# A dynamic convolution on eight cores: no zero products in the opening, kernels mixed between products, VectorE merging two chunks, x_hi ahead of w_hi, weights in 4 KB runs

## The diff under test

- The 48 zero products and their tile go; keep_awake(14) becomes keep_awake(12).
- Block 1 is mixed in pieces on TensorE: kernel 0, the row of block 1, kernel 1, two products of chunk 0, the top of block 1, kernel 2, two more products, two with w_lo, kernel 3. The products of chunk 1 with block 0 come ahead of those with block 1. kdiag is made ahead of the first mixing step of block 0 on VectorE.
- x_hi of chunk 1 is made ahead of w_hi of block 1. For image 1, w_hi and w_lo move behind x_hi and x_lo of its first chunk (chunk 7).
- Chunks 5 and 6: ScalarE adds the bias to x in the ring, and VectorE then merges PSUM, scaled, into the ring; neither y nor GpSimd takes part. Two groups of statistics of image 2 move from the end of image 0 into image 1.
- The weights lie in memory as [partition, block, half, kernel, 256], so that each of the eight loads has one run of 4 KB in each partition where it had four of 1 KB.

```diff
         xlo = sb("x_lo", [P, 2, CT, COLS], f16)
         y = sb("y", [P, 2, CT, COLS])
-        w = sb("weight", [P, CT, KERNELS, CT, P])
+        w = sb("weight", [P, CT, 2, KERNELS, HALF * P])
         mix = sb("mixed_weight", [P, CT, CT, P])
         whi = sb("w_hi", [P, 2, CT, CT, P], f16)
         pa = sb("params", [P, n_par])
         ones = sb("ones", [P, P])
-        zeros = sb("zeros", [P, P], f16)
         bst = sb("chunk_stats", [P, 2, CT, CHUNKS, 6])
         SQ = 32
...
             return mix_p[:, :].rearrange("p (t c) -> p t c", t=CT) if o == 1 else mix[:, o]
+        def kernel_part(o, k, tiles):
+            return w[:, o, :, k] if tiles == whole else w[:, o, tiles.start // HALF, k]
+        def mixed_part(o, tiles):
+            if tiles == whole:
+                return mix[:, o].rearrange("p (h t) c -> p h (t c)", h=2)
+            return mix[:, o, tiles].rearrange("p t c -> p (t c)")
+        def halves_of(k):
+            return w[:, :, :, k].rearrange("p o h c -> p (o h) c")
+        def mixed_halves():
+            return mix[:, :].rearrange("p o (h t) c -> p (o h) (t c)", h=2)
         def flat(tile):
...
+        MERGED = [CHUNKS - 2, CHUNKS - 1]
+        PLAIN = [f for f in range(LAST) if f not in MERGED]
+        def place(f):
+            return PLAIN.index(f)
         TAIL = [(t, 0, COLS) for t in range(CT - 1)] + [(CT - 1, 0, COLS // 2), (CT - 1, COLS // 2, COLS)]
...
             sp.dma_start(pa[:, early_par:], par[:, early_par:]).then_inc(params_in, 16)
             for j in range(2 * CT):
-                o, tiles = j // 2, slice(j % 2 * HALF, (j % 2 + 1) * HALF)
-                sp.dma_start(w[:, o, :, tiles], wt[:, o, :, tiles]).then_inc(weight_in[j], 16)
+                sp.dma_start(w[:, j // 2, j % 2], wt[:, j // 2, j % 2]).then_inc(weight_in[j], 16)
             for f in range(CHUNKS, RING):
                 load(f)
             for f in range(LAST):
-                sp.wait_ge(add_done, CT * (f + 1))
+                if f in MERGED:
+                    sp.wait_ge(merge_done, CT * (MERGED.index(f) + 1))
+                else:
+                    sp.wait_ge(add_done, CT * (place(f) + 1))
                 sp.dma_start(out_d[f // CHUNKS, :, :, pixels(f)], ring(f)).then_inc(chunk_out[f % RING], 16)
                 if f + RING < TOTAL:
...
                 act.wait_ge(mm_done, k + 1)
-                if f >= 2:
-                    act.wait_ge(add_done, CT * (f - 2) + t + 1)
-                nc.scalar.activation(y[:, f % 2, t], acc[k % BANKS][:, 0:COLS], ACT.Identity, bias=obias[:, t:t + 1],
+                if place(f) >= 2:
+                    act.wait_ge(add_done, CT * (place(f) - 2) + t + 1)
+                nc.scalar.activation(y[:, place(f) % 2, t], acc[k % BANKS][:, 0:COLS], ACT.Identity, bias=obias[:, t:t + 1],
                                      scale=oscale[:, f // CHUNKS % 2, t:t + 1]).then_inc(evac_done, 1)
...
                 act.wait_ge(weight_in[2 * o], 16)
                 act.wait_ge(weight_in[2 * o + 1], 16)
-                nc.scalar.activation(mix[:, o, tiles], w[:, o, 0, tiles], ACT.Copy,
+                nc.scalar.activation(mixed_part(o, tiles), kernel_part(o, 0, tiles), ACT.Copy,
                                      scale=ez[:, 0:1]).then_inc(first_mix0_ready, 1)
...
             first_hi(0, 3)
             first_whi(0, rear)
-            first_whi(1, whole)
             for t in range(CT):
                 first_hi(1, t)
+            first_whi(1, whole)
             absolute_sum(4)
             first_mix0(3, whole)
...
             for f in range(TOTAL):
                 b, n = divmod(f, CHUNKS)
-                at = ({"guess": (3, 3), "exp": (4, 2), "mix": (4, 2), "split": (5, 2)} if b == 0 else
+                at = ({"guess": (3, 3), "exp": (4, 2), "mix": (4, 2), "split": (6, 0)} if b == 0 else
                       {"guess": (3, 0), "exp": (4, 0), "mix": (4, 1), "split": (5, 2)})
                 for t in range(CT):
                     if t == 0 and f >= 2 and f + SPLIT_AHEAD < TOTAL:
                         split(f + SPLIT_AHEAD)
-                    if f < LAST:
+                    if f in MERGED:
+                        nc.scalar.activation(ring(f)[:, t], ring(f)[:, t], ACT.Identity,
+                                             bias=obias[:, t:t + 1]).then_inc(merge_biased, 1)
+                    elif f < LAST:
                         evacuate(f, t)
                     if f == LAST - 1:
...
             step(nc.vector.memset(mv[:, :, :], 0.0))
             step(nc.vector.memset(hid[:, HIDDEN:HIDDEN + 1], 1.0))
-            step(nc.vector.memset(zeros[:, :], 0.0))
             nc.vector.memset(ones[:, :], 1.0).then_inc(const_ready, 1)
             after()
...
             dve.wait_ge(ksum_ready, 1)
             dve.wait_ge(weight_in[0], 16)
-            step(first_mix(0, 0, front))
-            after(1)
+            after()
             norm_scale(0)
             dve.wait_ge(params_in, 16)
                                     ez[:, KN].unsqueeze(2).to_broadcast([P, KERNELS, P]),
                                     ALU.mult).then_inc(kdiag_ready, 1)
-            after()
+            step(first_mix(0, 0, front))
+            after(1)
             norm_bias(0)
+            after()
             step(first_mix(0, 1, front))
             block_unit(0)
...
+            def merge(f, t):
+                dve.wait_ge(merge_biased, CT * MERGED.index(f) + t + 1)
+                dve.wait_ge(mm_done, CT * f + t + 1)
+                nc.vector.scalar_tensor_tensor(out=ring(f)[:, t], in0=acc[(CT * f + t) % BANKS][:, 0:COLS],
+                                               scalar=oscale[:, f // CHUNKS % 2, t:t + 1], in1=ring(f)[:, t],
+                                               op0=ALU.mult, op1=ALU.add).then_inc(merge_done, 1)
             def stats_at(b, n, t):
                 if b == 0:
                     when = {(0, 0): near + 1, (0, 2): near + 2, (1, 0): near + 3, (2, 2): near + 4, (2, 3): near + 5,
-                            (3, 2): near + 6, (5, 2): far, (6, 2): far + 1, (6, 3): far + 2}
+                            (3, 2): near + 6, (6, 2): far}
                 else:
                     when = {(0, 2): near + 3, (0, 3): near + 4, (1, 0): near + 5, (1, 3): near + 6,
                             (2, 2): far, (4, 0): far + 1, (6, 2): far + 2}
+                    if b == 1:
+                        when = {(0, 0): near + 1, (0, 2): near + 2, (0, 3): near + 3, (1, 0): near + 4,
+                                (1, 2): near + 5, (2, 0): near + 6, (2, 2): far, (4, 0): far + 1, (6, 2): far + 2}
                 return when.get((n, t), TOTAL)
                 b, n = divmod(f, CHUNKS)
                 at = ({"means": (3, 3), "mean": (3, 3), "var": (3, 3), "norms": (4, 0), "logits": (4, 2),
-                       "att": (4, 3), "mix": [(4, 3), (5, 0), (5, 1)], "split": (5, 3)} if b == 0 else
+                       "att": (4, 3), "mix": [(4, 3), (5, 0), (5, 1)], "split": (6, 1)} if b == 0 else
                       {"means": (2, 1), "mean": (2, 1), "var": (3, 0), "norms": (3, 1), "logits": (3, 3),
                        "att": (4, 1), "mix": [(4, 2), (5, 0), (5, 1)], "split": (6, 0)})
                 for t in range(CT):
+                    if t == 0 and f - 1 in MERGED:
+                        for tile in range(CT):
+                            merge(f - 1, tile)
                     if (ahead := stats_at(b, n, t)) < TOTAL:
                         for tile in range(CT):
...
             def add(f, t):
-                pool.wait_ge(evac_done, CT * f + t + 1)
-                nc.gpsimd.tensor_tensor(ring(f)[:, t], ring(f)[:, t], y[:, f % 2, t], ALU.add).then_inc(add_done, 1)
-            for f in range(LAST):
+                pool.wait_ge(evac_done, CT * place(f) + t + 1)
+                nc.gpsimd.tensor_tensor(ring(f)[:, t], ring(f)[:, t], y[:, place(f) % 2, t],
+                                        ALU.add).then_inc(add_done, 1)
+            for f in PLAIN:
                 for t in range(CT):
                     add(f, t)
...
             def bank_free(f, o):
                 if CT * f + o >= BANKS:
-                    pe.wait_ge(evac_done, CT * f + o - BANKS + 1)
+                    user, tile = divmod(CT * f + o - BANKS, CT)
+                    if user in MERGED:
+                        pe.wait_ge(merge_done, CT * MERGED.index(user) + tile + 1)
+                    else:
+                        pe.wait_ge(evac_done, CT * place(user) + tile + 1)
             def tail_product(j):
...
-            PACED = 48
-            paced = [0]
-            def pace(bank, weights):
-                if paced[0] < PACED:
-                    paced[0] += 1
-                    nc.tensor.matmul(bank[:, 0:P], weights, zeros[:, :], start=False, stop=False)
             def high(f, o, tiles=range(CT)):
...
                     pe.wait_ge(first_whi_ready, o + 2 if o or t >= HALF else 1)
```

(64 more changed lines are left out.)

## What the kernel has to compute

```python
def conv(x, ...):                           # called as x + conv(group_norm(x), ...)
    h = relu(batchnorm(mean(x, (2, 3)) @ fc_w.T))          # (32, 32)
    ch_att = sigmoid(h @ ch_w.T + ch_b)                    # per input channel
    fl_att = sigmoid(h @ fl_w.T + fl_b)                    # per output channel
    kn_att = softmax(h @ kn_w.T + kn_b)                    # 4 kernels
    agg_w = einsum("bk,koc->boc", kn_att, weight)          # an own 512x512 matrix for each image
    y = einsum("bchw,boc->bohw", x * ch_att, agg_w) * fl_att
    return (y - bn_m) * bn_g / sqrt(bn_v + 1e-5) + bn_b
```

## Where the time went without the edit

| | us |
|---|---|
| median of 3 runs (307.3 to 308.92) | 307.53 |
| profiled execution, its own time | 306.97 |
| its span, slowest core | 305.2 |
| busy PE (modelled) / VectorE / ScalarE / GpSimd | 271.4 / 213.6 / 222.7 / 169.3 |

### Its profile

How to read it: one execution, slowest core, us unless ns; L and a number is a source line. 1 busy time by engine, 2 the same in 40 slices (tenths; PEclk the granted TensorE clock), 3 DMA queues, 4 the chain that set the end, 5 groups by cost and what they waited for, 6 DMA issues and landing times.

```text
span 305.2 us, 4105 instructions; the slowest of 8 cores (303.4 to 305.2 us)
## 1 busy us (share of the span) xinstructions
PE 271.4 (89%) x1472; PEld 143.1 (47%) x1472; DVE 213.6 (70%) x341; ACT 222.7 (73%) x311; POOL 169.3 (55%) x124
## 2 busy tenths in 40 slices
PE   0005699999999979999999999999999999999996
PEld 0003455555555535555555555555555555555554
DVE  2788785899988999975999869647798332222202
ACT  1001887899689399888795999778995998777730
POOL 0200000099857858864469787656399776565440
DMA  7999999817556767766643573811312333333314
GB/s 175 310 328 312 273 312 295 286 73 262 158 152 216 232 240 241 243 242 241 208 155 120 198 247 81 318 58 66 120 37 85 120 120 122 120 121 122 121 71 172
DMA packets 33045, 56.26 MB, mean 184 GB/s; under 512 B 1280, under 2 KB 31488, under 8 KB 33024
## 3 DMA queue, kind: packets, MB, share of 16 engines
q1 hardware_dynamic: 33024, 55.99, 56.0%
HBM read 30.29 MB, written 25.69 MB: 183 GB/s over the span
## 4 chain that ended last, share of the span: by engine, by line
PE 66%; DVE 9%; ACT 9%; SPq 7%; DMA 4%; issue 4%; ACTq 0%; DVEq 0%
PE product L978 10%; PE product L983 10%; PE product L987 9%; PE product L963 9%; PE product L962 9%; PE product L964 9%; DMA weight<-wt 4%; SPq L275 3%; ACT y L330 3%; SPq L281 3%; ACT x_norm L311 3%; DVE x_lo L679 3%; DVE mixed_weight L653 2%; PE product L1007 2%; PE product L1038 1%
## 5 line engine op out<-in xcount | busy, mean ns | idle before, releaser
L902 POOL TENSOR_TENSOR x_ring<-x_ring,y 128x448 f32<-128x448 f32 x108 | 166.1, 1557 | 102.2 <-ACT y L330 101.9
L330 ACT ACTIVATE y<-product,out_bias,out_scale 128x448 f32<-128x448 f32 x108 | 77.0, 717 | 23.8 <-PE product L964 16.3
L679 DVE TENSOR_TENSOR x_lo<-x_norm,x_hi 128x1792 f16<-128x1792 f32 x27 | 60.9, 2254 | 44.3 <-ACT x_hi L321 44.3
L311 ACT ACTIVATE x_norm<-x_ring,norm_bias,norm_scale 128x448 f32<-128x448 f32 x108 | 80.6, 752 | 0.0
L963 PE MATMUL product<-x_lo,w_hi 128*128 128x448 f16 x200 | 70.5, 352 | 0.0
L964 PE MATMUL product<-x_hi,w_lo 128*128 128x448 f16 x200 | 70.5, 352 | 0.0
L962 PE MATMUL product<-x_hi,w_hi 128*128 128x448 f16 x200 | 70.5, 352 | 0.0
L479 DVE BATCH_NORM_STATS2 chunk_stats<-x_ring 128x6 f32<-128x448 f32 x84 | 45.4, 610 | 1.8 <-DMA x_ring<-x 1.7
L321 ACT ACTIVATE x_hi<-x_norm 128x1792 f16<-128x1792 f32 x26 | 44.1, 1697 | 0.8
L978 PE MATMUL product<-x_hi,w_hi 128*128 128x448 f16 x200 | 41.9, 353 | 1.8 <-ACT x_hi L321 1.8
L983 PE MATMUL product<-x_hi,w_lo 128*128 128x448 f16 x200 | 41.9, 352 | 0.0
(11 more groups left out here) (122 smaller groups left out, 206.1 us busy)
## 6 DMA issues: line engine op xcount, KB each, us to landing
out<-x_ring SPq DMA_DIRECT2D x27, 896.0 KB, 4.3
x_ring<-x SPq DMA_DIRECT2D x21, 896.0 KB, 6.1
x_ring<-x SPq DMA_DIRECT2D x11, 448.0 KB, 10.7
weight<-wt SPq DMA_DIRECT2D x8, 512.0 KB, 12.1
x_ring<-x SPq DMA_DIRECT2D x6, 224.0 KB, 12.3
out<-x_ring SPq DMA_DIRECT2D x3, 224.0 KB, 2.0
params<-par SPq DMA_DIRECT2D x1, 326.0 KB, 13.8
out<-x_ring SPq DMA_DIRECT2D x2, 112.0 KB, 1.7
```

The lines of the kernel that those rows point to most:

```text
L311: ins = nc.scalar.activation(xn[:, f % 2, t], ring(f)[:, t], ACT.Identity, bias=nbias[:, b % 2, t:t + 1], scale=nscale[:, b % 2, t:t + 1])
L330: nc.scalar.activation(y[:, f % 2, t], acc[k % BANKS][:, 0:COLS], ACT.Identity, bias=obias[:, t:t + 1], scale=oscale[:, f // CHUNKS % 2, t ...
L679: nc.vector.tensor_tensor(lo_of(f), norm_of(f), hi_of(f), ALU.subtract).then_inc(lo_ready, 1)
L902: nc.gpsimd.tensor_tensor(ring(f)[:, t], ring(f)[:, t], y[:, f % 2, t], ALU.add).then_inc(add_done, 1)
```

## Measured

Change in run time: +0.55%.

| | before | after |
|---|---|---|
| median of 22 runs each, us | 307.32 | 309.21 |
| ratio, 95% interval | | 1.0055 [1.0042, 1.0068] |
| profiled execution, us | 306.97 | 310.60 |
| spans of the eight cores, us | 303.4 to 305.2 | 299.9 to 308.8 |
| TensorE reaches chunk 2, median of the cores, us | 61.74 | 60.35 |

The account below looks back on a forecast made before the run. The prediction took TensorE to set the end from the opening on, unless VectorE or ScalarE falls behind. It summed 307.5 - 2.9 (opening) - 1.5 (gap ahead of chunk 7) = 303.1 us, range 301.0 to 306.3.

Parts of the forecast that it names:

- the opening: TensorE's stretch at the start of the kernel: without zero products and with mixing in pieces, it ends 2.9 us sooner.
- the gap ahead of chunk 7: TensorE's only later gap, 1.8 us: x_hi made earlier and bias without waiting for products nearly close it, gaining 1.5 us.
- The rival that was named: Chunks 7 to 10: VectorE makes x_lo or w_lo late, TensorE idles some 6 us, 309.5 us; chance of slower 0.09.
- the zeros: In the opening: removing 48 zero products of 0.06 us each saves about 2.8 us of TensorE work.
- a gain of 0.1 us: In the opening: about 1.9 us of mixing fills weight waits, but later waits eat nearly all; 0.1 us is left.
- the 4 KB runs: Weight loads in the opening: may land a little sooner, counted as nothing since the diagonals come at about the same moment.
- Four merges: VectorE's merges for chunks 5 and 6: eight counted, roughly 0.6 us each, about 5 us of VectorE work.

## Looking back

### Why the prediction was wrong

**The main cause.** After the change TensorE waits up to 5.1 us in chunk 10 for fc_sums, the sums from which the attention of image 2 is made, and its clock then falls to half, an estimated 2.5 us more on the slowest core. The wait comes from the order on VectorE: the statistics of chunk 21, whose load lands late, stand ahead of the variance that fc_sums needs. With this one group moved behind the variances the changed kernel took 303.48 us (ratio 0.9889 [0.9863, 0.9914]), every core at clock 1.000. With the whole schedule of statistics as before, which leaves that group in its place, it took 307.48 us, and in its longest execution, the one profiled, it waited up to 4.2 us.

**The step that failed.** The prediction said that what shortens the opening and closes the gap ahead of chunk 7 reaches the end unless VectorE or ScalarE falls behind, and added both gains to the end. It looked at the work of the engines alone and put the transfers at nothing. The transfers did not move with TensorE. On the slowest core TensorE came for fc_sums 4.0 us earlier (141.9 us, before 145.9), while the load of chunk 21 was issued 6.4 us later (134.59, before 128.15) and the variance behind it was made 5.2 us later (143.87, before 138.68). In the kernel before, VectorE then stood 3.5 us for ScalarE's guess of the root, which in program order follows an evacuation of chunk 10 and so comes earlier when TensorE does. That slack nearly covers the 4.0 us, so on this core, as an estimate from these rows, it is the later load that made most of the wait. Over the cores TensorE came 3.5 us earlier and the load was issued 2.0 us later (means 130.9 and 128.9 us).

The trace of before showed how thin the slack was. The prediction called a gap of 1.8 us the only later one, which holds for the slowest core; on another TensorE already waited 0.7 us for fc_sums, and on four cores VectorE already waited 1.6 to 3.2 us for that load.

Strict order on VectorE is also what the Trainium skill states (PSUM — Partial Sum Buffer, "Engine vs sequencer instructions": the queues of ScalarE, VectorE and GpSimd are strict FIFO). The trace agrees: finished means stood 2.77 us behind another chunk's load.

**The rival that was named.** The prediction gave 309.5 us for its strongest other side: VectorE, with six groups of statistics in image 1, late with x_lo or w_lo, and TensorE idle some 6 us around chunks 7 to 10. Time and place were nearly those measured (309.21 us, chunk 10), the mechanism was not: it was fc_sums, and VectorE stood idle for a load. That the number came so near is luck. Slower had been given a chance of 0.09.

**The opening, forecast 2.9 us.** The right sign, half the size: chunk 2 began 1.4 us earlier (medians 60.35 and 61.74 us). The term that was mis-sized is the stretch from the start of mixing to chunk 2: it took 26.1 us where it had taken 26.55, a gain of 0.45 us. With the zeros put back it took 28.0 us. So the zeros cost 1.9 us there in the changed order, where 2.8 were counted (48 times 0.06 is 2.9), and the new order by itself made the stretch 1.45 us longer, where a gain of 0.1 us was left over: the row of block 1 now lies inside it (0.5 us), and TensorE waits there for w_hi, w_lo and x_lo (0.5, 0.2 and 0.4 us on the slowest core). The other 0.9 us is an earlier start of mixing (medians 34.26 and 35.18 us), which the prediction counted as nothing; whether the 4 KB runs or the earlier diagonals gave it was not tried apart.

**The gap ahead of chunk 7, forecast 1.5 us.** Right: all of the 1.8 us went. Four merges took 2.45 us, 0.6 us each as counted. With no chunk merged, 2.9 us of waits for w_lo stood there instead.

**The size of the whole.** The forecast gain was 4.4 us. With the group moved the gain was 3.5 us (306.99 to 303.48), near the 1.4 and 1.8 us of the two steps above. The one core of the changed kernel that had no wait went from 304.3 to 299.9 us, 4.4 us, but a single core is thin evidence.

**The zeros and the clock.** The idea that the zeros kept the clock up is refuted: without them and without the wait all cores read 1.000.

**What stays open.** Why the loads come later than before. In the changed kernel loads and stores stand back to back from chunk 1 on. Of the 56 rounds on all cores up to the load of chunk 21, 42 took 8 to 9 us, 13 took 9 to 10.7 us, and one took less than 8; in the kernel before, 13 took less than 8 us. Without the merges the load of chunk 21 came no earlier (mean 131.0 us), and with each store held until the load ahead of it had landed the rounds grew to a mean of 9.5 us. Which of the cores is the slowest changes from run to run.

### What to carry to other kernels

Before adding a gain to the end, look for the next thing that does not move with it: for each later input, when it is ready, when it is needed, and how much slack VectorE and the transfers have there. On an engine that works in order, work that nothing needs soon and that waits for a load belongs behind work that TensorE waits for; moving one group here turned 0.55% lost into 1.1% gained. And on eight cores look at the spread: the slowest one is the time, however much the others gain.

### What the runs showed of the hardware

The clock makes a long wait dearer. In the profiled execution of the changed kernel cores with a wait of 0 to 2.0 us for fc_sums kept a mean granted clock of 1.000, those with 3.7 to 5.1 us read 0.989 to 0.994. Core 2 read 0.57 and then 0.74 in the ten microseconds that hold the end of its wait, and 1.00 from 155 us on; its products took 0.37 us and then 0.19 us, that is a stretch at 1.2 GHz and then 2.4 GHz again. This agrees with the Trainium skill (TensorE: Matmul & The Clock Gate, "What's actually happening": the throttled state is the default and activity releases it). It was not only one long wait that did it: with no chunk merged, core 2 waited three times for w_lo, 2.9 us in all, and read 0.52 between 110 and 115 us.

Load and store in flight together were faster than one after the other: a mean of 8.8 us for a round (7.5 to 10.7), where 9.5 us (8.7 to 11.0) were measured in turn.
